# A seventh place for expert weights, expert loops written out, and weight loads sent when their place is free

## The chip, the cores and the metric

The kernel runs on one core of one Trainium2 chip. The metric is the device time of one execution in microseconds, the median of the runs. A core has TensorE (matrix products), VectorE, ScalarE, GpSimd (here also the sender of indirect DMAs), SyncE (the sender of plain DMAs) and 16 DMA engines that all senders share. In the profile PE is TensorE, PEld its weight load, DVE VectorE, ACT ScalarE, POOL GpSimd, SP SyncE; SPq is SyncE's sequencer.

## The reference

One decoder layer on 4 x 512 tokens of width 512, in float32, cut to its steps:

```python
x = layernorm(x + attn(x))        # gated recurrence: q, v, gate projections, a scan over tokens, output projection
x = layernorm(x + token_expert(x))# 4 experts chosen by token id: silu(x Wg') * (x Wu') Wd', all three from ctx_2048
x = layernorm(x + moe(x))         # 64 experts, the 8 best per token, at most 128 tokens per expert

def moe(x):                                        # T = 2048 tokens, E = 64, K = 8, H = 512, I = 192, CAP = 128
    w, sel = top_k(softmax(x @ gate_w.T), K); w = w / sum(w)
    xin[e] = the first CAP tokens (in order) that chose e
    h = silu(xin @ wg) * (xin @ wu)                # per expert, [128, 192]
    out = h @ wd                                   # per expert, [128, 512]
    y[token] += w * out[e, slot]                   # for every token and chosen expert
```

## The kernel before

**Stages.** The recurrence runs first (to about 230 us), then the second layer in 19 tiles of 128 tokens (`tile`, to about 410 us; a tile is sorted to one of the four experts), then the lists of tokens per expert, then the 64 experts as 32 pairs q, then the last sums and the last layernorm.

**A pair.** Two experts s = 0, 1 with 128 rows each. GpSimd gathers the rows from DRAM (`x2_d`) into `xin` (`gather`, L1536) four pairs ahead (U = 4), TensorE transposes them (`rows_in`, L794), multiplies by gate and up weights (`gate_up`, L809), transposes the hidden rows (L818) and multiplies by the down weights (L832, L836). ScalarE scales the rows into one of two pairs of `obuf` (L1392). GpSimd adds them in DRAM into one of two sums `y_d` by an indirect DMA with accumulation (L1563); an add into a sum is sent only when the one before it into that sum has landed (`before_add`).

**Splitting.** Gate and up products run as three passes, high x high, high x low, low x high: ScalarE copies a half of a pair's weights (s = 0 or 1) in rounded form to a high buffer (`w_high`, L1363), VectorE subtracts it to give the low part in `parts` (`w_low`, L1090). There are four high buffers, two halves for each of two pairs in turn (`xres_r`, `yn_r`, `z_hi`, `z_lo`).

**Places.** The weights of a pair are 2304 KB: two up halves of 768 KB (`load_up`, L424), a down part of 512 KB (`load_down`, L427) and a rest of 256 KB in `wrest` (`load_rest`, L430). `raw` has RING = 6 places; pair q lies at `place(q)` = (q + 4) mod 6. The gathered rows of pairs 0, 1, 2 mod 4 lie in `gateT`, which the recurrence used for its gates; those of 3 mod 4 in `yT`, with the SiLU and the hidden rows.

**The order of loads** is written out by hand on SyncE, which sends in order and waits in order. Pairs 0 and 1 are loaded at the start of the second stage, pairs 2 to 5 as the second stage's experts finish (their weights lie in the first four places), each behind the landing of the one before; the lists (`chosen`) are fetched behind the first half of the last of them. From then on `load_turn` sends the ups of pair q + 1 and the down of pair q. It waits for the place to be free (`up3_done`, `dn3_done`), for the load of the same kind four pairs earlier to have landed (they share a semaphore), and, when `paced`, for the landing of the second load back in the stream (`landed`, L513). So two loads are under way at a time.

**Loops.** TensorE runs pairs 4 to 27 in a loop of twelve pairs, the other engines in loops of four pairs (`Fori`); addresses and semaphore values in them come from registers.

Of the kernel before, what the change touches and what calls it, by code (L numbers as in the profile page):

```python
# [41 lines left out]
RING = 6  # L42
# [8 lines left out]
RAW = max(RING * WRING, NB * BLOCK)  # L51
assert S == D and XE == 4 and XE * BLOCK <= (RING - 2) * WRING and BLOCK == WRING and NS == NT + XE - 1 and RING == XE + 2
# [50 lines left out]
def decoder_kernel(nc, blocks_h, x_h, wq_h, wv_h, wg_h, wo_h, par_h, tid_h, gwT_h, wffn_h, const_h, tri_h, out_h):  # L103
    with ExitStack() as ctx:
# [58 lines left out]
        def place(q):  # L163

            return ((q + RING - 2) % RING) * WRING

# [4 lines left out]

        TURNS = RING // math.gcd(RING, U)
        assert (NP - 2 * U) % (U * TURNS) == 0

        def weights_at(t, q, at, n):
            return t[:, bass.ds(place(q) + at, n)]
# [7 lines left out]
        yT = sb("yT", [P, KD, S])  # L184
        gateT = sb("gateT", [P, 2 * KD * S])
# [5 lines left out]
        with nc.sbuf_tensor("z_raw", [P, KD, S], F32) as z_raw:  # L191
            pass
        z_lo = sb("z_lo", [P, KD, S], F32R)
        z_hi = sb("z_hi", [P, KD, S], F32R)
        blank = z_raw[:, :, :].rearrange("p k s -> p (k s)")[:, 0:EROW]
# [54 lines left out]
        yTf = yT[:, :, :].rearrange("p k s -> p (k s)")  # L250
        xin = [[gateT[:, (2 * u + s) * EROW:(2 * u + s + 1) * EROW] for s in range(2)] for u in range(3)]
        xin.append([yTf[:, s * EROW:(s + 1) * EROW] for s in range(2)])
# [3 lines left out]
        zf = [z[:, :, :].rearrange("p k s -> p (k s)") for z in (z_hi, z_lo)]  # L256
        whi = [[xres_r[:, 0:WUP], yn_r[:, 0:WUP]], [zf[s][:, 0:WUP] for s in range(2)]]
        rest = yTf[:, 2 * EROW:]
        sg = rest[:, 0:2 * FI].rearrange("p (s f) -> p s f", s=2)
        hb = rest[:, 2 * FI:2 * FI + 3 * P]  # L260
        hT = sb("hT", [P, 3 * P])
        obuf = sb("obuf", [P, 2, 2, D])
        assert WUP <= KD * D and 2 * EROW + 2 * FI + 3 * P <= KD * S


        yodd = raw[:, 0:NT * D].rearrange("p (t d) -> p t d", t=NT)
        ysum = raw[:, NT * D:2 * NT * D].rearrange("p (t d) -> p t d", t=NT)
# [91 lines left out]
        assert [place(q) for q in range(NP - U, NP)] == [(n + 2) * WRING for n in range(U)] and NT * D == 2 * WRING  # L359
# [27 lines left out]
        def _(sp):  # L387
# [87 lines left out]
            with sp.Fori(1, (NS - 1) // 2) as i:  # L475
# [13 lines left out]
            for e in range(XE):  # L489
                q = e + 2  # L490
# [82 lines left out]
        def _(pe):  # L573
# [223 lines left out]
            def gate_up(q, u):  # L797
                for s in range(2):
                    for n, (xp, hi) in enumerate(((1, True), (1, False), (0, True))):
# [7 lines left out]
                        for k in range(KD):  # L807
                            w = whi[u % 2][s][:, k * 2 * FI:(k + 1) * 2 * FI] if hi else weights_at(parts, q, s * WUP + k * 2 * FI, 2 * FI)
# [4 lines left out]
            def pair(q, u, turn, r):  # L813

# [5 lines left out]
                if not static or q + 1 < NP:  # L820
                    gate_up(q + 1, (u + 1) % U)
# [12 lines left out]
                for s in range(2):  # L834
                    h0, h1 = s * FR, (s + 1) * FR
                    nc.tensor.matmul(PB[5 + s][:, :], hT[h0:h1, 2 * P:3 * P], wrest[h0:h1, rest_at(r)],  # L836
# [36 lines left out]
        def _(dve):  # L873
# [214 lines left out]
            def w_low(q, u, s):  # L1088
                dve.wait_ge(wh3_made, 2 * q + s + 1)
                V.tensor_tensor(weights_at(parts, q, s * WUP, WUP), weights_at(raw, q, s * WUP, WUP), whi[u % 2][s],  # L1090
# [78 lines left out]
            def pair(q, u, turn):  # L1169
# [4 lines left out]
                if not static or q + 2 < NP:  # L1174
                    w_low(q + 2, (u + 2) % U, 0)
                if not static or q + 1 < NP:
                    hidden(q + 1, (u + 1) % U)
                if not static or q + 2 < NP:
                    rows_low3(q + 2)
                    w_low(q + 2, (u + 2) % U, 1)  # L1180
# [23 lines left out]
            with dve.Fori(1, NP // U - 1) as i:  # L1204
                for u in range(U):
                    pair(i * U + u, u, i)
            for u in range(U):
                pair(NP - U + u, u, NP // U - 1)
# [21 lines left out]
        def _(act_):  # L1230
# [145 lines left out]
            def pair(q, u, turn):  # L1376
# [3 lines left out]
                for s in range(2):  # L1380
                    if not static or q + 2 < NP:
                        w_high(q + 2, (u + 2) % U, turn + (u + 2) // U, s)
# [13 lines left out]
            for q in range(2):  # L1396
                w_high(q, q, 0, 0)
                w_high(q, q, 0, 1)
# [229 lines left out]
```

## Time and profile before

| | |
|---|---|
| median of 3 runs | 799.4 us (797.76 to 802.92) |
| profiled execution | 798.15 us, span 796.3 us |
| mean granted TensorE clock | 0.933 |
| busy: PE, DVE, ACT, POOL | 671.9 (84%), 476.5 (60%), 337.9 (42%), 422.1 (53%) us |
| DMA | 175.50 MB, mean 220 GB/s; q1 (plain) 44.8%, q0 (indirect) 23.4% of 16 engines |
| longest parts of the chain | DMA into raw from wffn_h 20%, PE L719 13%, PE L594 11%, DMA into wrest 10% |

The span is the time from the first to the last instruction in the trace. Busy time is an average over stages that have different limits, so the views by stretch say more. The DMA share is the mean busy share of the 16 engines; packets of two queues may overlap on one engine, so it can pass 1. In the chain of waits a step is followed back to what released it.

### The profile page before, as it was taken

The numbers are of one execution on the slowest core, as the hardware profiler recorded it, in microseconds if no ns is written. First come the engines' busy times: TensorE is split into PE (matmuls) and PEld (weight loads), VectorE is DVE, ScalarE is ACT, GpSimd is POOL, SyncE is SP. The second block draws the span as 40 slices with busy tenths as digits, with TensorE's granted clock in tenths as the row PEclk, the third lists the DMA queues.
The fourth block names the chain that finished last, engine by engine and source line by source line (L and its number), as shares of the span: only waits on it lengthen the run. The fifth ranks groups of instructions, "written<-read, shape, count | busy, mean of one in ns | idle before, by whom it ended". The sixth has DMA issues, their size and how long they took to land.

```text
span 796.3 us, 11797 instructions
## 1 busy us (share of the span) xinstructions
PE 671.9 (84%) x3232; PEld 521.8 (66%) x3233; DVE 476.5 (60%) x1118; ACT 337.9 (42%) x492; POOL 422.1 (53%) x483
## 2 busy tenths in 40 slices
PE   4999999898929999999815999999998799878455
PEld 3778778677717888888714777777667566657122
DVE  5455445466623656566626988987876777754016
ACT  4132322233522334333330677676764565554105
POOL 1020322325440666766664488888886587666305
PEclk9999999999969999999955999999998999998778
DMA  9960300305137334434983899999999999998787
GB/s 357 370 232 0 132 28 14 146 1 209 56 122 275 109 107 140 137 126 137 306 276 111 315 325 328 341 315 291 297 326 322 297 338 351 345 301 230 140 293 269
DMA packets 80118, 175.50 MB, mean 220 GB/s; under 512 B 7624, under 2 KB 8142, under 8 KB 78544
## 3 DMA queue, kind: packets, MB, share of 16 engines
q1 hardware_dynamic: 60816, 125.78, 44.8%
q0 software_dynamic: 19264, 49.24, 23.4%
q8 instruction: 21, 0.34, 0.2%
q14 instruction: 17, 0.14, 0.1%
HBM read 130.54 MB, written 46.17 MB: 222 GB/s over the span
## 4 chain that ended last, share of the span: by engine, by line
DMA 41%; PE 37%; issue 6%; DVE 5%; POOL 5%; ACT 2%; SPq 2%; POOLq 0%; ACTq 0%; DVEq 0%
DMA raw<-wffn_h 20%; PE pb L719 13%; PE pb L594 11%; DMA wrest<-wffn_h 10%; DMA y_d<-obuf,idx 5%; PE pb L629 3%; DMA raw<-y_d 3%; PE pb L809 2%; PE pb L741 2%; DMA par<-par_h 1%; PE pb L863 1%; PE pb L708 1%; POOL rstC L1438 1%; PE pb L735 1%; POOL xs_d L1451 1%
## 5 line engine op out<-in xcount | busy, mean ns | idle before, releaser
L594 PE MATMUL pb<-parts 128*128 128x512 f32 x576 | 140.1, 400 | 13.6 <-ACT parts L1303 10.1
L594 PEld LDWEIGHTS pb<-parts 128*128 128x128 f32 x576 | 109.1, 192 | 37.3 <-ACT parts L1303 9.8
L1563 POOL DMA_INDIRECT y_d<-obuf,idx x64 | 111.1, 1736 | 35.8 <-issue 22.4
L719 PE MATMUL pb<-parts,z_hi 128*128 x456 | 113.6, 405 | 3.6 <-issue 2.2
L719 PEld LDWEIGHTS pb<-parts,z_hi 128*128 128x128 f32 x456 | 86.3, 192 | 24.8 <-issue 6.0
L1536 POOL DMA_INDIRECT gateT<-x_d,idx x48 | 67.3, 1401 | 53.7 <-issue 42.4
L1392 ACT ACTIVATE obuf<-pb,wgt 128x512 f32<-128x512 f32 x64 | 41.6, 693 | 51.8 <-PE pb L836 36.3
L832 PE MATMUL pb<-raw,hT 128*128 128x512 f32 x128 | 61.8, 605 | 1.3 <-ACT hT L1379 1.3
L809 PE MATMUL pb<-parts,x_r 128*128 128x384 f32 x256 | 58.4, 352 | 0.0
L809 PEld LDWEIGHTS pb<-parts,x_r 128*128 128x128 f32 x256 | 48.6, 199 | 0.0
L1368 ACT ACTIVATE x_r<-pb 128x512 fp32r<-128x512 f32 x64 | 34.9, 598 | 26.5 <-PE pb L794 25.2
L879 DVE TENSOR_TENSOR parts<-raw,parts 128x2048 fp32r<-128x2048 f32 (+1 forms) x12 | 27.3, 2285 | 28.4 <-ACT parts L1303 25.9
L1156 DVE TENSOR_TENSOR x_r<-pb,x_r 128x512 fp32r<-128x512 f32 x64 | 41.3, 685 | 2.2 <-ACT x_r L1368 2.2
L1437 POOL TENSOR_TENSOR rstE<-mvE,eps 128x1 f32<-128x1 f32 x16 | 5.0, 311 | 69.2 <-DVE mvE L1001 69.0
L1090 DVE TENSOR_TENSOR parts<-raw,z_hi 128x1536 f32 (+1 forms) x16 | 28.1, 1758 | 22.4 <-ACT z_hi L1363 22.4
L818 PEld LDWEIGHTS pb<-cst,yT 128*128 128x128 f32 x96 | 10.3, 146 | 46.5 <-DVE yT L1166 32.4
L1502 POOL TENSOR_TENSOR pw<-ebase,d 128x8 f32<-128x8 f32 x19 | 31.6, 1662 | 11.9 <-DVE d L1062 11.8
L818 PE MATMUL pb<-cst,yT 128*128 128x128 f32 x96 | 18.4, 303 | 22.0 <-DVE yT L1166 22.0
L1262 ACT ACTIVATE x1row<-xres,rstE 128x512 f32<-128x512 f32 x16 | 13.0, 815 | 54.7 <-POOL rstE L1439 54.7
L836 PE MATMUL pb<-wrest,hT 64*128 64x512 f32 x128 | 36.1, 641 | 0.0
L1029 DVE TENSOR_TENSOR z_raw<-z_raw,pb 128x512 f32<-128x512 f32 x19 | 13.1, 688 | 35.5 <-ACT z_raw L1327 35.5
L1090 DVE TENSOR_TENSOR parts<-raw,xres_r 128x1536 f32 (+1 forms) x16 | 28.2, 1760 | 10.3 <-ACT xres_r L1363 10.1
(180 smaller groups left out, 1455.9 us busy)
## 6 DMA issues: line engine op xcount, KB each, us to landing
raw<-wffn_h SPq DMA_DIRECT2D x64, 768.0 KB, 7.0
raw<-wffn_h SPq DMA_DIRECT2D x32, 512.0 KB, 6.7
raw<-blocks_h SPq DMA_DIRECT2D x8, 1024.0 KB, 6.4
wrest<-wffn_h SPq DMA_DIRECT2D x32, 256.0 KB, 6.9
raw<-y_d SPq DMA_DIRECT2D x16, 512.0 KB, 6.1
xs_d<-z_raw SPq DMA_DIRECT2D x1, 4902.0 KB, 29.7
ubuf<-xs_d SPq DMA_DIRECT2D x19, 258.0 KB, 2.7
yT<-xs_d SPq DMA_DIRECT2D x19, 256.0 KB, 2.8
```

The costliest lines, as they stand in the source:

```text
L594: last = nc.tensor.matmul(bank[:, :], w[wp][:, k, m * P:(m + 1) * P], parts[:, bass.ds((b % 2) * BLOCK + xp + k * S, S)], start=(n + k == ...
L719: last = nc.tensor.matmul(bank[:, :], rows[xp][:, k * P:(k + 1) * P], parts[:, bass.ds(e * BLOCK + wp + k * D, D)], start=(n + k == 0), st ...
L809: last = nc.tensor.matmul(PB[2 + s][:, 0:2 * FI], x3[xp][:, s, k * P:(k + 1) * P], w, start=(n + k == 0), stop=(n == 2 and k == KD - 1))
L832: nc.tensor.matmul(PB[5 + s][:, :], hT[:, s * P:(s + 1) * P], weights_at(raw, q, 2 * WUP + s * D, D), start=True, stop=False)
L836: nc.tensor.matmul(PB[5 + s][:, :], hT[h0:h1, 2 * P:3 * P], wrest[h0:h1, rest_at(r)], start=False, stop=True).then_inc(dn3_done, 1)
L1090: V.tensor_tensor(weights_at(parts, q, s * WUP, WUP), weights_at(raw, q, s * WUP, WUP), whi[u % 2][s], ALU.subtract).then_inc(wl3_made, 1)
L1156: V.tensor_tensor(x3[0][:, s, :], PB[s][:, :], x3[1][:, s, :], ALU.subtract).then_inc(xl3_made, 1)
L1368: A.activation(x3[1][:, s, :], PB[s][:, :], ACT.Copy).then_inc(xh3_made, 1)
L1392: A.activation(obuf[:, u % 2, s, :], PB[5 + s][:, :], ACT.Copy, scale=wgt[:, u, s:s + 1]).then_inc(o_made, 1)
L1502: O.tensor_tensor(pw8[:, :], ebase[:, :], d8[:, :], ALU.pow).then_inc(pw_made, 1)
L1536: O.indirect_dma_start(xin[u][s], None, x2_d, bass.IndirectOffsetOnAxis(idx3[:, u, s:s + 1], 0), bounds_check=T + P - 1, oob_is_err=True). ...
L1563: O.indirect_dma_start(y_d[y], bass.IndirectOffsetOnAxis(idx4[:, u, s:s + 1], 0), obuf[:, u % 2, s, :], None, bounds_check=T + P - 1, oob_ ...
```

## The change

- RING is 7. The seventh place is `gateT`, with a low part of its own (`gate_parts`). `place(q)` is (q + 4) mod 7. The gathered rows move from `gateT` to `yTf` and `z_rawf`, two pairs in each; SiLU and hidden rows move to the last quarters of `xres` and `yn`.
- The high buffers are three (`xres_r`, `yn_r`, `z_hi`), taken in turn by half; `w_high` waits for the half that used its buffer three halves ago.
- Pair 2 is loaded after the second stage's row loads 3 to 6; pairs 3 to 6 follow the ends of its experts.
- `load_turn` is never paced.
- All pairs are written out on all five engines.
- The last sums use places 1 to 4 of `raw` in place of 0 to 3.

```diff
-RING = 6
+RING = 7
...
         def place(q):
-            return ((q + RING - 2) % RING) * WRING
+            return ((q + RING - 3) % RING) * WRING
...
         def weights_at(t, q, at, n):
-            return t[:, bass.ds(place(q) + at, n)]
+            if place(q) == RAW:
+                return (gateT if t is raw else gate_parts)[:, at:at + n]
+            return t[:, place(q) + at:place(q) + at + n]
...
-        xin = [[gateT[:, (2 * u + s) * EROW:(2 * u + s + 1) * EROW] for s in range(2)] for u in range(3)]
-        xin.append([yTf[:, s * EROW:(s + 1) * EROW] for s in range(2)])
+        rows_of = [yTf, z_rawf]
+        xin = [[rows_of[u // 2][:, (2 * (u % 2) + s) * EROW:(2 * (u % 2) + s + 1) * EROW] for s in range(2)] for u in range(U)]
...
-        whi = [[xres_r[:, 0:WUP], yn_r[:, 0:WUP]], [zf[s][:, 0:WUP] for s in range(2)]]
+        whi = [xres_r[:, 0:WUP], yn_r[:, 0:WUP], z_hi[:, :, :].rearrange("p k s -> p (k s)")[:, 0:WUP]]
+        def high_of(n, s):
+            return whi[(2 * n + s) % 3]
...
+            load_tiles(1)
+            load_tiles(2)
+            load_pair(2)
+            with sp.Fori(3, (NS - 1) // 2) as i:
+                load_tiles(i)
...
             for e in range(XE):
-                q = e + 2
+                q = e + 3
...
             for q in range(RING, 2 * U):
-                load_turn(q, q % U, q // U, q > RING)
-            with sp.Fori(2, NP // U - 1) as i:
-                for u in range(U):
-                    load_turn(i * U + u, u, i)
-            for q in range(NP - U, NP):
-                load_turn(q, q % U, q // U)
+                load_turn(q, q % U, q // U, False)
+            for q in range(2 * U, NP):
+                load_turn(q, q % U, q // U, False)
...
-            for u in range(U):
-                pair(u, u, 0, u)
-            with pe.Fori(0, (NP - 2 * U) // (U * TURNS)) as i:
-                for n in range(U * TURNS):
-                    pair(i * (U * TURNS) + U + n, n % U, i * TURNS + 1 + n // U, (U + n) % RING)
-            for u in range(U):
-                pair(NP - U + u, u, NP // U - 1, (NP - U + u) % RING)
+            for q in range(NP):
+                pair(q, q, q // U)
...
-            def w_high(q, u, turn, s):
-                act_.wait_ge(wgu_l[u][s], 16 * (turn + 1))
-                wait_past(act_, up3_done, 2 * (q - 2) + s + 1)
-                A.activation(whi[u % 2][s], weights_at(raw, q, s * WUP, WUP), ACT.Copy).then_inc(wh3_made, 1)
+            def w_high(q, n, turn, s):
+                act_.wait_ge(wgu_l[n % U][s], 16 * (turn + 1))
+                wait_past(act_, up3_done, 2 * q + s - 2)
+                A.activation(high_of(n, s), weights_at(raw, q, s * WUP, WUP), ACT.Copy).then_inc(wh3_made, 1)
...
-            for q in range(2):
-                w_high(q, q, 0, 0)
-                w_high(q, q, 0, 1)
+            w_high(0, 0, 0, 0)
+            w_high(0, 0, 0, 1)
+            w_high(1, 1, 0, 0)
...
             rows_high3(1)
+            w_high(1, 1, 0, 1)
```

SyncE at the start of the second stage; L424, L427 and L430 before (L434, L437, L440 after) are the four loads of a pair, `yT<-xs_d` the row load of a tile, `ubuf<-xs_d` its residual. Before, behind the two pairs:

```order
L424 DMA raw<-wffn_h 128x3x512 x2
L427 DMA raw<-wffn_h 128x2x512
L430 DMA wrest<-wffn_h 128x512
L475 UNCONDITIONAL_BRANCH
L475 ISA
L459 ISA [waits tx_done]
L459 DMA yT<-xs_d 128x512
```

and now, at the end of the second group of tile loads:

```order
L469 DMA yTf<-xs_d 128x512 [waits tx_done]
L475 DMA ubuf<-xs_d 128x516 [waits id2_made,r2_made]
L434 DMA gateT<-wffn_h 128x3x512 x2
L437 DMA gateT<-wffn_h 128x2x512
L440 DMA wrest<-wffn_h 128x512
L495 UNCONDITIONAL_BRANCH
L495 ISA
L469 ISA [waits tx_done]
L469 DMA yTf<-xs_d 128x512
```

The loads of pair 2 now stand between the tile loads of the second stage, ahead of the row load of tile 7.

SyncE in the expert stage, two turns of the stream; `wgu_l`, `wd_l`, `wr_l` count landed loads (up half, down, rest; the number is the pair mod 4), `up3_done` and `dn3_done` free a place. Before:

```order
L424 DMA raw<-wffn_h 128x3x512 [waits wgu_l0_0,wgu_l3_1,up3_done]
L424 DMA raw<-wffn_h 128x3x512 [waits wgu_l0_1,wr_l2,wd_l2,up3_done]
L427 DMA raw<-wffn_h 128x2x512 [waits dn3_done,wgu_l0_0,wr_l3,wd_l3]
L430 DMA wrest<-wffn_h 128x512
```

and now:

```order
L434 DMA gateT<-wffn_h 128x3x512 [waits wgu_l1_0,up3_done]
L434 DMA gateT<-wffn_h 128x3x512 [waits wgu_l1_1,up3_done]
L437 DMA raw<-wffn_h 128x2x512 [waits dn3_done,wr_l0,wd_l0]
L440 DMA wrest<-wffn_h 128x512
L434 DMA raw<-wffn_h 128x3x512 [waits wgu_l2_0,up3_done]
L434 DMA raw<-wffn_h 128x3x512 [waits wgu_l2_1,up3_done]
L437 DMA gateT<-wffn_h 128x2x512 [waits dn3_done,wr_l1,wd_l1]
L440 DMA wrest<-wffn_h 128x512
```

The second landing that each load waited for is gone; the free place and the load of the same kind four pairs earlier are still waited for.

ScalarE at the start of the expert stage; L1363 (now L1371) are the high copies, L1368 (L1376) the row copies, L1374 (L1382) the SiLUs, L1379 (L1388) the copy of the transposed hidden rows. Before:

```order
L1363 ACTIVATE xres_r<-raw 128x1536 [waits wgu_l0_0,rt_done]
L1363 ACTIVATE yn_r<-raw 128x1536 [waits wgu_l0_1]
L1363 ACTIVATE z_hi<-raw 128x1536 [waits wgu_l1_0]
L1363 ACTIVATE z_lo<-raw 128x1536 [waits wgu_l1_1]
L1368 ACTIVATE x_r<-pb 128x512 [waits scaty_2,tx3_done,scaty_1,scaty_0]
L1368 ACTIVATE x_r<-pb 128x512 [waits tx3_done]
L1374 ACTIVATE yT<-pb 128x192 [waits up3_done] x2
L1368 ACTIVATE x_r<-pb 128x512 [waits tx3_done] x2
L1379 ACTIVATE hT<-pb 128x384 [waits ta3_done]
```

and now:

```order
L1371 ACTIVATE z_hi<-raw 128x1536 [waits wgu_l1_0]
L1376 ACTIVATE x_r<-pb 128x512 [waits scaty_2,tx3_done,scaty_1,scaty_0]
L1376 ACTIVATE x_r<-pb 128x512 [waits tx3_done]
L1382 ACTIVATE xres<-pb 128x192 [waits up3_done] x2
L1376 ACTIVATE x_r<-pb 128x512 [waits tx3_done] x2
L1371 ACTIVATE xres_r<-raw 128x1536 [waits up3_done,wgu_l1_1]
L1388 ACTIVATE hT<-pb 128x384 [waits ta3_done]
```

The high copy for the second half of pair 1 moves behind the SiLUs of pair 0 and the row copies of pair 1, and gains a wait for a finished half.

## Rows read from the trace of the kernel before

**Rows 1.** Windows by stage, core 0: stretch, its length, busy us (instructions) per engine, PEclk, DMA share, GB/s

```profile
436.00:455.00 19.00, 18.79 (x107) 15.95 (x106) 17.50 (x39) 12.79 (x20) 7.61 (x7) 0.97 0.82 280
455.00:525.00 70.00, 70.00 (x368) 52.17 (x367) 62.03 (x146) 47.74 (x72) 57.47 (x41) 1.00 1.06 332
525.00:575.00 50.00, 47.23 (x249) 36.05 (x249) 40.07 (x102) 33.33 (x51) 43.72 (x27) 1.00 1.02 299
...
605.00:645.00 40.00, 30.16 (x146) 22.75 (x143) 26.61 (x61) 21.15 (x33) 24.69 (x17) 0.91 1.01 307
645.00:695.00 50.00, 45.04 (x230) 34.26 (x229) 38.59 (x92) 30.11 (x47) 38.47 (x26) 0.97 1.07 348
695.00:730.00 35.00, 27.63 (x131) 21.32 (x131) 20.73 (x43) 18.19 (x29) 21.80 (x15) 0.91 1.01 302
```

**Rows 2.** Chain of waits, 440 to 760 us: start, us, what

```profile
457.55 6.57 DMA wrest<-wffn_h
464.38 8.04 DMA raw<-wffn_h
...
694.63 8.59 DMA y_d<-obuf,idx
```

**Rows 3.** Waits, 440 to 745 us: engine, line, what it waited for, us, times, longest

```profile
PE pb L818 <- DVE yT L1166: 22.0, 12, 4.3
```

**Rows 4.** Waits of SyncE's queue, 440 to 745 us

```profile
SPq L513 <- DMA raw<-wffn_h: 101.2, 37, 4.8
```

**Rows 5.** DMA, 436 to 730 us: queues, then issues with median us to landing

```profile
q1 hardware_dynamic: 31606, 61.33, 58.0%
q0 software_dynamic: 12805, 32.10, 44.6%
...
y_d<-obuf,idx POOLq DMA_INDIRECT x58, 7.1
```

**Rows 6.** Line L818 on TensorE, 455 to 530 us: min/median/max ns, first and last start

```profile
L818 PE MATMUL pb<-cst,yT x27: 272/273/332, 456.9 to 525.2; 128*128 128x128 f32 x27
```

**Rows 7.** Timeline, 277 to 291 us: start, us, engine, line, operation

```profile
278.00 0.33 SPq L459 DMA_DIRECT2D yT<-xs_d  x1
...
290.49 0.60 PE L708 MATMUL pb<-cst,yT 128*128 128x128 f32 x4
```

**Rows 8.** The page's DMA issues: count, KB each, median us to landing

```profile
yT<-xs_d SPq DMA_DIRECT2D x19, 256.0 KB, 2.8
```

**Rows 9.** DMA issues, 525 to 575 us

```profile
raw<-wffn_h SPq DMA_DIRECT2D x7, 768.0 KB, 8.9
```

**Rows 10.** DMA, 645 to 695 us: queue and issues

```profile
q1 hardware_dynamic: 6230, 12.10, 64.2%
...
raw<-wffn_h SPq DMA_DIRECT2D x11, 768.0 KB, 6.4
...
y_d<-obuf,idx POOLq DMA_INDIRECT x11, 6.8
```

**Rows 11.** DMA queues, first 40 us

```profile
q1 hardware_dynamic: 5392, 14.51, 97.8%
```

**Rows 12.** DMA queues, 440 to 565 us: code loads

```profile
q8 instruction: 6, 0.10, 0.3%
```

**Rows 13.** Timeline, 439 to 445 us

```profile
439.27 1.09 ACT L1368 ACTIVATE x_r<-pb 128x512 fp32r<-128x512 f32 x2
...
440.83 1.48 ACT L1363 ACTIVATE xres_r<-raw 128x1536 fp32r<-128x1536 f32 x1
...
441.11 1.75 DVE L1090 TENSOR_TENSOR parts<-raw,z_lo 128x1536 fp32r<-128x1536 f32 x1
...
443.04 0.86 PE L809 MATMUL pb<-parts,x_r 128*128 128x384 f32 x4
```

**Rows 14.** Timeline of GpSimd, first and last add of s = 0

```profile
455.17 1.64 POOL L1563 DMA_INDIRECT y_d<-obuf,idx  x1 [0.20 <-issue]
...
745.60 1.55 POOL L1563 DMA_INDIRECT y_d<-obuf,idx  x1 [2.44 <-DMA y_d<-obuf,idx]
```

More of the change, by code:

```diff
@@ L50 @@
 WRING = 2 * WUP + 2 * D
-RAW = max(RING * WRING, NB * BLOCK)
-assert S == D and XE == 4 and XE * BLOCK <= (RING - 2) * WRING and BLOCK == WRING and NS == NT + XE - 1 and RING == XE + 2
+RAW = NB * BLOCK
+assert S == D and XE == 4 and BLOCK == WRING and NS == NT + XE - 1 and RING == XE + 3 and (RING - 1) * WRING == RAW
 NEG = -3.0e38
@@ L183, in decoder_kernel @@
         states = sb("states", [P, S])
-        yT = sb("yT", [P, KD, S])
-        gateT = sb("gateT", [P, 2 * KD * S])
+        yTf = sb("yTf", [P, U * EROW])
+        yT = yTf[:, 0:KD * S].rearrange("p (k s) -> p k s", k=KD)
+        with nc.sbuf_tensor("gateT", [P, WRING], F32) as gateT:
+            pass
+        gate_parts = sb("gate_parts", [P, WRING], F32R)
+        assert 2 * KD * S == WRING and U * EROW >= KD * S
         with nc.sbuf_tensor("yn", [P, KD, D], F32) as yn:
@@ L190, in decoder_kernel @@
         tri = ubuf[:, 0, 0:M_N]
[L191 removed]
+        with nc.sbuf_tensor("z_rawf", [P, U * EROW], F32) as z_rawf:
             pass
[L193 removed]
+        z_raw = z_rawf[:, 0:KD * S].rearrange("p (k s) -> p k s", k=KD)
+        z_lo = sb("z_lof", [P, U * EROW], F32R)[:, 0:KD * S].rearrange("p (k s) -> p k s", k=KD)
         z_hi = sb("z_hi", [P, KD, S], F32R)
[L195 removed]
+        blank = z_rawf[:, 0:EROW]
         rbuf = xres
@@ L358, in decoder_kernel @@
         OT = NT // 8
-        assert [place(q) for q in range(NP - U, NP)] == [(n + 2) * WRING for n in range(U)] and NT * D == 2 * WRING
+        assert [place(q) for q in range(NP - U, NP)] == [n * WRING for n in (4, 5, 6, 0)] and NT * D == 2 * WRING
         PT = 8
@@ L474, in _, with load_tiles @@
             load_pair(1)
-            with sp.Fori(1, (NS - 1) // 2) as i:
+            def load_tiles(i):
                 load_rows(2 * i + 1, 1)
@@ L811, in gate_up, with pair @@
                     last.then_inc(up3_done, 1)
-            def pair(q, u, turn, r):
+            def pair(q, n, turn):
+                u = n % U
                 static = isinstance(q, int)
@@ L1167, in hidden, with pair @@
                                            PB[2 + s][:, FI + P:2 * FI], ALU.mult, ALU.mult).then_inc(h_made, 1)
-            def pair(q, u, turn):
+            def pair(q, n, turn):
+                u = n % U
                 static = isinstance(q, int)
@@ L1203, in _ @@
                 pair(u, u, 0)
[L1204 to L1208, printed above, removed]
+            for q in range(U, NP):
+                pair(q, q, q // U)
             ch.clear()
@@ L1374, in silu3, with pair @@
                 A.activation(sg[:, s, :], PB[2 + s][:, 0:FI], ACT.Silu).then_inc(sg_made, 1)
-            def pair(q, u, turn):
+            def pair(q, n, turn):
+                u = n % U
                 static = isinstance(q, int)
@@ L1381, in pair @@
                     if not static or q + 2 < NP:
-                        w_high(q + 2, (u + 2) % U, turn + (u + 2) // U, s)
+                        w_high(q + 2, n + 2, turn + (u + 2) // U, s)
                     if not static or q + 1 < NP:
@@ L1404, in _ @@
             rows_high3(1)
+            w_high(1, 1, 0, 1)
             for u in range(U):
                 pair(u, u, 0)
-            with act_.Fori(1, NP // U - 1) as i:
-                for u in range(U):
-                    pair(i * U + u, u, i)
-            for u in range(U):
-                pair(NP - U + u, u, NP // U - 1)
+            for q in range(U, NP):
+                pair(q, q, q // U)
             for t in range(NT):
@@ L1543, in weights @@
                     pool.wait_ge(xin_l[u][s], 16 * (turn + 1))
-                rows, first = (gateT, 2 * u * EROW) if u < 3 else (yTf, 0)
+                rows, first = rows_of[u // 2], 2 * (u % 2) * EROW
                 O.tensor_tensor(wgt[:, u, :], ebase[:, 0:2], rows[:, bass.ds(first + D + 2 * q, 2, EROW + 1)],
@@ L1569, in _ @@
                 weights(q, q, 0)
-            for u in range(U):
-                pair(u, u, 0)
-            with pool.Fori(1, NP // U - 1) as i:
-                for u in range(U):
-                    pair(i * U + u, u, i)
-            for u in range(U):
-                pair(NP - U + u, u, NP // U - 1)
+            for q in range(NP):
+                pair(q, q % U, q // U)
             ch.clear()
```

31 lines of the change are left out of this document (13 added, 18 removed).

## The prediction

> **What bounds the kernel now.** I read the windows by stage first, to see which resource is full where. From 455 us to 730 us, the stretch in which the expert pairs run, the 16 DMA engines stand at a share of 1.01 to 1.07 in every stretch, while TensorE is full only at the beginning: 70.00 us of 70 in 455:525, but 30.16 of 40 in 605:645 and 27.63 of 35 in 695:730 [rows 1]. A share above 1 means that packets of two queues overlap on an engine. Then the chain of waits, to see what the end hangs on: from 457 us it is load after load of expert weights, each one sent when an earlier one has landed [rows 2]. The waits agree. TensorE stands still for 22.0 us in all at the transposes of the hidden rows (L818), which come late through VectorE and ScalarE because a weight half has not landed [rows 3]. And the sender, SyncE, waits 101.2 us at L513, the line in `landed`, for earlier loads into `raw` [rows 4].
>
> So two questions decide: how much engine time the weights need, and whether the engines have gaps that the waiting sender leaves.
>
> The engine time comes from the queues between 436 us (first load of the expert stage) and 730 us (the last has landed), 294 us [rows 5]. The weights (q1) take 58.0%: 170.5 us for 26 pairs, 6.56 us per pair. Gathers and adds (q0) take 44.6%: 131 us for 58 adds, that is 29 pairs, 4.5 us per pair. Together 11.1 us of work per pair, 10.8 us at the summed share of 1.03. TensorE needs 8.5 us per pair: 27 transposes, three a pair, from 456.9 to 525.2 us are eight periods of 68.3 us together [rows 6]. TensorE starts with six pairs in memory, uses up that lead at about 2 us a pair and is then paced by DMA.
>
> **The seventh place.** It lets one more pair be loaded ahead of 436 us, so 25 instead of 26 pairs share the full stretch. The load is moved to about 278 us, when the second stage uses the engines little; there 6.56 us of work lie beside TensorE's tiles. What is queued behind it on SyncE and on its queue is the row load of tile 7, sent at 278.00 us and needed by the transposes at 290.49 us [rows 7]: 12.5 us of room, against 6.6 us to move the pair and 2.8 us for a row load by itself [rows 8]. I cost that at nothing; without the cover it would be a microsecond or two of one tile. The loads that follow the end of each of the second stage's four experts stay four pairs, and the lists are fetched behind the same one of them. Gain: 6.56 / 1.03 = **6.4 us**. It is a gain only because DMA work, not TensorE, sets the pace at the end.
>
> **Loads sent when their place is free.** In the old order a load k waits for load k-2, so two are under way. The gain is what the engines leave idle because of that. The best long stretches reach a share of 1.07 under the old rule; 455:525 has 1.06, 525:575 1.02, 605:645 1.01, 695:730 1.01 [rows 1]. The gap to 1.07 is 0.7 + 2.5 + 2.4 + 2.1 = 7.7 us of work, 7.2 us of time. One bound is nothing: in 525:575 a load took 8.9 us to land against 6.4 us in 645:695 [rows 9, 10], so there the transfers themselves were slow, and a load sent earlier would land no earlier if it is the slow packets that count. The other bound is about 10 us, if an unbroken queue also lifts the good stretches by 0.01. That a single queue with many loads sent at once fills the engines is shown by the first 40 us: 97.8% with nothing beside it [rows 11]; with adds and gathers beside it and two loads under way, 436:455 had 0.82, most of which is TensorE not having freed a place yet, and that stays. I take **5 us**, nearer to 7.2 than to 0, since a load has dead time in which it moves nothing: 2.8 us for 256 KB [rows 8], of which the moving at the pair's rate is 6.56 x 256 / 2304 = 0.7 us. Two loads of 768 KB at a time can hardly cover the pauses between the adds.
>
> **Loops written out.** Registers and branches go from five engines. None of them but SyncE's DMA queue is on the chain from 457 us, so I cost the removal at nothing; it may give TensorE's feeders a tenth of a microsecond per pair, which DMA pacing hides. What is added is code: TensorE's loop of twelve pairs was fetched once, now all 32 pairs are. In 440:565 six packets of 16 KB on q8 took 0.3% of the engines [rows 12], 0.003 x 16 x 125 / 6 = 1.0 us of one engine each. At that rate the stretch 565 to 712 us, which has none now, gets about seven: 7 us of a single engine, 0.4 us if they are spread over 16, up to 7 us if they all fall on one engine on which every load waits. I take **0.5 us lost**. TensorE was full in 455:525 with these packets coming, so the fetch itself starves nobody.
>
> **Three high buffers in place of four.** The wait of `w_high` becomes one half stricter, but the half it waits for is the one whose SiLU stands just ahead of it on ScalarE, so it adds no wait in the steady order. At the start it does: the copy for the second half of pair 1 moves behind two SiLUs and four row copies. In the trace ScalarE would have it from 440.4 to 441.9 us; VectorE took that half up at 441.11 us and TensorE needed its low part at 443.04 us [rows 13]. VectorE begins 0.8 us later and ends at about 443.65 us, so TensorE waits **0.6 us**, once. The other moves of buffers (row tiles, SiLU and hidden rows, the places of the last sums) change addresses, not order.
>
> **Sum.** The profiled execution took 798.15 us (span 796.3): -6.4 - 5 + 0.5 + 0.6 = -10.3 us, 787.9 us. The median of the runs shown is 799.4 us, 1.25 us above it; on that basis I forecast 789.1, say **789 us**, 1.3% faster. With the bounds of the unknown costs the case runs from 784 (10 us from sending early) to 794.
>
> **Rivals.**
> *Only the place counts.* Sending earlier gives nothing, because the slowest engine's packets, not unsent loads, make the shares of 1.01; the 8.9 us landings speak for it, the 1.07 stretches under the same rule against it. -6.4 + 1.1 = -5.3: 794 us.
> *The engines fill better than any row shows*, 1.09 from 455 us on: -13.6 for place and gap, and 275 x 0.02 / 1.09 = 5 us more: 781 us. Little speaks for it; more is out of reach, as 11.1 us of work per pair can't come down to TensorE's 8.5 us at such shares.
> *Slower: the adds fall behind the deeper queue.* An add into one of the two sums may be sent only when the last add into that sum has landed. Adds go from 455.17 us (pair 0) to 745.60 us (pair 31): 9.37 us per pair [rows 14], landing in 7.1 us [rows 5] plus half a microsecond until the next is sent. If four pairs of loads under way instead of two loads make an add land in more than 8.9 us, this chain sets the pace; at 9.5 us, 31 x (10.0 - 9.37) = 20 us: 819 us. For it: single adds already land in 8.6 us [rows 2]. Against it: in 645:695, where weights hold 64.2% of the engines, adds land in 6.8 us, sooner than the 7.1 us of the whole [rows 5, 10]. The Trainium skill bears on this (DMA: Bandwidth & Descriptors, section Queues, rings and completion order): an engine goes round its queues packet by packet. By that rule an add's packet stands behind one packet of weights however many are queued, and this rival would cost nothing; the 6.8 us agree.
>
> **How the numbers follow.** A measurement of this kernel can tell about 1% from no change, that is 8 us. Forecast (784 to 794): 0.52, of which 0.44 below 791.4. Only the place: 0.23, of which 0.03 below. Better filling: 0.10. Slower: 0.15. Faster by over 1%: 0.57; within 1%: 0.26; slower by over 1%: 0.17, with 0.02 from places that misfire in ways not seen here. The range 780 to 803 leaves out most of the slower rival and half of the better filling, about 0.18.
>
> **What the profile after would show.** The place: a load into `gateT` at about 278 us, no stall of TensorE near 290 us, and 25 loads of pairs after 436 us. Sending early: no waits of SyncE at the old `landed`, shares of 1.05 or more throughout 455 to 720 us, up to four pairs under way, and so landings of weights of 20 us and more; TensorE's waits at the transposes of the hidden rows down from 22.0 us to about 12. Adds still landing in 7 to 8 us. Code: about seven more q8 packets. I would be wrong if adds land in 9 us or more, if shares stay at 1.03 with loads queued, or if TensorE's waits stay near 22 us.

## The result, and the profile after

The changed kernel took 777.79 us (median of four runs, 774.62 to 779.55), the kernel before 798.81 beside it: ratio 0.9723, 95% interval 0.9673 to 0.9773. I had forecast 789 us with a range from 780 to 803. The sign was right, the gain of 21 us was twice the forecast, and the time lies below the range. Ratios here and below leave out single runs over 1.5% above the fastest of their kernel, which the medians count.

The span of the profiled execution (772.7 us) is 23.6 us shorter than the one of before. TensorE's transposes of the hidden rows go from 431.0 us (pair 0) to 714.5 us (pair 31), before from 439.9 to 738.1: 8.9 us came ahead of the pairs, 14.7 us within them.

Windows by stage of the changed kernel, with the columns of [rows 1]:

```profile
436.00:455.00 19.00, 19.00 (x105) 14.53 (x104) 17.29 (x42) 13.71 (x22) 10.60 (x8) 1.00 0.96 295
455.00:525.00 70.00, 67.11 (x350) 50.15 (x349) 56.10 (x139) 44.58 (x67) 59.15 (x38) 1.00 1.07 345
525.00:575.00 50.00, 46.51 (x242) 34.03 (x242) 39.63 (x96) 32.51 (x51) 43.87 (x27) 1.00 1.07 341
...
605.00:645.00 40.00, 37.71 (x198) 28.51 (x198) 31.81 (x83) 24.35 (x37) 34.75 (x22) 1.00 1.07 341
645.00:695.00 50.00, 45.25 (x234) 32.94 (x232) 36.82 (x88) 32.91 (x50) 43.66 (x28) 1.00 1.06 338
695.00:730.00 35.00, 22.75 (x101) 14.43 (x101) 11.61 (x23) 13.37 (x23) 22.73 (x14) 0.87 0.70 106
```

The shares rose as forecast, to 1.06 and 1.07. The last column rose much more: in 525:575 from 299 to 341 GB/s, 14% more bytes for 5% more share, in 605:645 from 307 to 341 [rows 1]. The engines not only had fewer gaps; more bytes went through them in the time that they were "busy".

Queues and issues of the changed kernel, 436 to 710 us (against [rows 5, 9, 10, 12]):

```profile
q1 hardware_dynamic: 29539, 57.29, 57.9%
q0 software_dynamic: 12567, 31.36, 45.2%
q8 instruction: 11, 0.18, 0.3%
...
raw<-wffn_h SPq DMA_DIRECT2D x39, 768.0 KB, 17.9
...
wrest<-wffn_h SPq DMA_DIRECT2D x25, 256.0 KB, 16.3
...
y_d<-obuf,idx POOLq DMA_INDIRECT x58, 7.7
```

25 pairs are loaded in this stretch. A load of 768 KB into `raw` takes 17.9 us to land, as several are queued, where it took 7.3 us before (436 to 730 us):

```profile
raw<-wffn_h SPq DMA_DIRECT2D x52, 768.0 KB, 7.3
```

An add takes 7.7 us instead of 7.1. By the rule that the prediction took from the Trainium skill (DMA: Bandwidth & Descriptors, section Queues, rings and completion order) a deeper queue of weights costs the adds nothing; 0.6 us more for an add, against 10.6 us more for a load, comes near it.

Waits of TensorE and of SyncE's queue (436 to 725 and 436 to 730 us), which answer to [rows 3, 4], and of ScalarE:

```profile
PE pb L808 <- DMA z_rawf<-x_d,idx: 10.8, 15, 1.3
PE pb L808 <- DMA yTf<-x_d,idx: 5.0, 8, 1.6
...
SPq L550 <- PE pb L850: 27.4, 8, 4.7
SPq L434 <- PE pb L823: 26.3, 20, 2.4
...
ACT obuf L1401 <- DMA y_d<-obuf,idx: 73.0, 46, 3.2
```

No matmul of TensorE waits for weights any more; where the prediction left about 12 us at the transposes of the hidden rows, none is left, and TensorE waits 15.8 us for gathered rows. SyncE's loads wait for places, not for landings. ScalarE waits 73.0 us for adds, and the chain of waits, which hung on loads [rows 2], now hangs on one add after another:

```profile
457.83 7.93 DMA y_d<-obuf,idx
467.46 7.62 DMA y_d<-obuf,idx
...
683.94 7.64 DMA y_d<-obuf,idx
```

From 457.83 to 683.94 us are 24 pairs at 9.42 us each. An add takes only 7.7 us of that. What fills the rest shows on GpSimd, which sends them (timeline, with the idle time ahead of each in brackets):

```profile
559.53 1.64 POOL L1570 DMA_INDIRECT y_d<-obuf,idx  x1 [0.21 <-DMA y_d<-obuf,idx]
561.48 1.59 POOL L1570 DMA_INDIRECT y_d<-obuf,idx  x1 [0.31 <-issue]
563.38 1.75 POOL L1543 DMA_INDIRECT yTf<-x_d,idx  x1 [0.30 <-issue]
565.43 1.05 POOL L1543 DMA_INDIRECT yTf<-x_d,idx  x1 [0.30 <-issue]
566.51 2.00 POOL L1552 TENSOR_TENSOR wgt<-ebase,z_rawf 128x2 f32<-128x2 f32 x1
568.71 1.65 POOL L1570 DMA_INDIRECT y_d<-obuf,idx  x1 [0.20 <-issue]
```

Two adds, two gathers and the power follow without a gap (the power is the operation on 128x2 elements that makes `wgt`, the factors by which ScalarE scales the rows of a later pair): GpSimd's round of 9.2 us here, 9.4 in the mean, is as long as a pair. That makes it the candidate for the new bound, which the experiments below test; [rows 1] already showed how near it was: 57.47 us of 70 in 455:525.

### The profile page after: what moved, and what is told of

Read it like the earlier page. It is cut to its first block, busy times and chain, and to the rows that moved or that the text cites. A ratio compares the mean times of both kernels' runs of the same rounds, so it can differ in the third digit from the quotient of the medians.

```text
span 772.7 us, 10893 instructions
## 1 busy us (share of the span) xinstructions
PE 661.1 (86%) x3232; PEld 511.1 (66%) x3233; DVE 471.3 (61%) x1118; ACT 336.9 (44%) x492; POOL 439.2 (57%) x483
## 4 chain that ended last, share of the span: by engine, by line
DMA 39%; PE 35%; issue 10%; POOL 6%; DVE 6%; ACT 3%; POOLq 1%; SPq 1%; DVEq 0%; ACTq 0%
DMA y_d<-obuf,idx 30%; PE pb L733 13%; PE pb L608 11%; PE pb L643 3%; DMA raw<-y_d 3%; DMA raw<-wffn_h 2%; PE pb L755 2%; DMA par<-par_h 1%; PE pb L873 1%; PE pb L722 1%; POOL y_d L1570 1%; POOL rstC L1445 1%; DMA wrest<-wffn_h 1%; PE pb L749 1%; POOL xs_d L1458 1%
## 5 line engine op out<-in xcount | busy, mean ns | idle before, releaser
L1543 POOL DMA_INDIRECT yTf<-x_d,idx x32 | 46.5, 1452 | 27.5 <-issue 16.2
L846 PE MATMUL pb<-raw,hT 128*128 128x512 f32 x108 | 52.2, 605 | 1.3 <-ACT hT L1388 1.3
L1543 POOL DMA_INDIRECT z_rawf<-x_d,idx x32 | 46.7, 1460 | 11.3 <-issue 9.4
L823 PE MATMUL pb<-parts,x_r 128*128 128x384 f32 x216 | 47.2, 340 | 0.4 <-DVE parts L1100 0.4
L1376 ACT ACTIVATE x_r<-pb 128x512 fp32r<-128x512 f32 x64 | 35.2, 613 | 21.9 <-PE pb L808 21.3
L1100 DVE TENSOR_TENSOR parts<-raw,xres_r 128x1536 fp32r<-128x1536 f32 x19 | 33.3, 1753 | 13.6 <-ACT xres_r L1371 13.6
L1100 DVE TENSOR_TENSOR parts<-raw,z_hi 128x1536 fp32r<-128x1536 f32 x18 | 31.6, 1753 | 16.4 <-ACT z_hi L1371 16.4
L823 PE MATMUL pb<-xres_r,x_r 128*128 128x384 f32 x176 | 39.9, 349 | 0.0
L1100 DVE TENSOR_TENSOR parts<-raw,yn_r 128x1536 fp32r<-128x1536 f32 x17 | 29.8, 1753 | 13.8 <-ACT yn_r L1371 13.8
L823 PE MATMUL pb<-yn_r,x_r 128*128 128x384 f32 x168 | 37.3, 344 | 0.0
L823 PE MATMUL pb<-z_hi,x_r 128*128 128x384 f32 x168 | 37.0, 341 | 0.0
## 6 DMA issues: line engine op xcount, KB each, us to landing
wrest<-wffn_h SPq DMA_DIRECT2D x32, 256.0 KB, 15.8
```

What stands on the lines that cost most here:

```text
L823: last = nc.tensor.matmul(PB[2 + s][:, 0:2 * FI], x3[xp][:, s, k * P:(k + 1) * P], w, start=(n + k == 0), stop=(n == 2 and k == KD - 1))
L846: nc.tensor.matmul(PB[5 + s][:, :], hT[:, s * P:(s + 1) * P], weights_at(raw, q, 2 * WUP + s * D, D), start=True, stop=False)
L1376: A.activation(x3[1][:, s, :], PB[s][:, :], ACT.Copy).then_inc(xh3_made, 1)
L1543: O.indirect_dma_start(xin[u][s], None, x2_d, bass.IndirectOffsetOnAxis(idx3[:, u, s:s + 1], 0), bounds_check=T + P - 1, oob_is_err=True). ...
```

## The experiments

Ratios are to the kernel before in the same session (its medians there 796 to 799 us), with 95% intervals.

| kernel | median us | ratio |
|---|---|---|
| changed kernel again (c_after) | 779.31 | 0.9749 (0.969 to 0.9809) |
| paced again, seven places (e_paced) | 789.07 | 0.9909 (0.9866 to 0.9952) |
| six of seven places, free (e_six) | 779.89 | 0.9821 (0.9741 to 0.99) |
| before, only unpaced (e_unpaced) | 781.93 | 0.9839 (0.9763 to 0.9914) |
| before, only written out (e_unroll) | 794.35 | 0.9954 (0.9912 to 0.9997) |
| three loads under way (e_pace3) | 777.63 | 0.9698 (0.9615 to 0.9782) |
| four loads under way (e_pace4) | 778.47 | 0.974 (0.9681 to 0.98) |
| power left out for pairs 4 to 31 (e_nowgt) | 769.66 | 0.9647 (0.9586 to 0.9709) |
| power between the gathers (e_wgtmid) | 773.13 | 0.9685 (0.9634 to 0.9737) |
| the same again (c_wgtmid) | 772.37 | 0.9664 (0.9588 to 0.9741) |
| the same, six places (e_six_mid) | 776.72 | 0.9717 (0.9643 to 0.9791) |

"Paced" is the old rule, where a load waits until the load two before it has landed; "free" is the new one, where it waits for its place alone.

**One part at a time.** The kernel before once more, and three kernels with one part of the change undone or done alone:

> The kernel before once more, unchanged, for its trace. If the stretches of low DMA share (1.01 to 1.02 in 525:575, 605:645 and 695:730) belong to the kernel, they stand at the same places again with packets of over 1 us; if they are chance, they stand elsewhere or are absent at the same time of about 798 us. If the 8.9 us by which the kernel after reaches its first pair earlier is chance, the first transposes of hidden rows come well before 439.9 us here; if not, within 1 or 2 us of it.

It took 803.34 us (one run), and its shares in 455:575 were 1.02 and 1.01 with 298 and 309 GB/s: the low rates are there again, now in 455:525 as well.

```diff
-                load_turn(q, q % U, q // U, False)
+                load_turn(q, q % U, q // U, True)
```

> The kernel after, but each weight load waits again for the second load back to land. Theory 1 (the engines' idle time under pacing was the cost): what is left is the place and whatever the layout gives ahead of the pairs, 6 to 15 us below before, 784 to 793 us, with DMA shares back at 1.01 to 1.05. Theory 2 (written-out code, not the loads, gives the time): it stays within 3 us of the kernel after, 775 to 781 us.

```diff
+SIX = 6
...
-            load_pair(2)
...
-                q = e + 3
+                q = e + 2
...
-                        sp.wait_ge(up3_done, 2 * (q + 1 - RING) + s + 1)
+                        sp.wait_ge(up3_done, 2 * (q + 1 - SIX) + s + 1)
...
-                sp.wait_ge(dn3_done, 2 * (q - RING) + 2)
+                sp.wait_ge(dn3_done, 2 * (q - SIX) + 2)
...
```

> The kernel after, but only six places are in use at a time: pair 2 is loaded when the second stage's experts finish, and a load waits for the pair six back. If the seventh place is worth its 6.4 us of engine time, 783 to 786 us. If GpSimd's cycle of 9.4 us per pair, or the adds, are the limit of the kernel after, one pair less ahead costs little: 777 to 780 us.

```diff
-            def load_turn(q, u, turn, paced=True):
+            def load_turn(q, u, turn, paced=False):
...
-                load_turn(q, q % U, q // U, q > RING)
+                load_turn(q, q % U, q // U)
```

> The kernel before with its six places and its loops, only the waits for the second load back are gone. If pacing is the main cost, 785 to 790 us (the 5 to 10 us sized in the prediction, or more), with shares of 1.06 and above; if sending early alone gives nothing, 797 to 801 us; if the adds fall behind the deeper queue, over 805 us with adds landing in 9 us or more.

The old rule put back into the changed kernel costs some 11 us; taken out of the kernel before, alone, it gains some 13. So free loads are the largest part, and larger than the 5 us of the prediction. The loops of all five engines written out, alone:

> The kernel before with nothing changed but that all loops over pairs are written out: six places, each load still waiting for the load two before it. The changed kernel with that wait put back (seven places, written out) took 789 us beside 796. First theory: written-out loops are worth nothing, and those 7 us are the seventh place; 794 to 799 us here. Rival: the written-out loops brought them, 787 to 791 us.

A gain of about 4 us, at the edge of the first theory's range, and its interval just leaves out nothing. The chain of waits of this kernel (start, us, what) shows one place where it comes from:

```profile
476.25 7.54 DMA wrest<-wffn_h
...
483.80 0.03 SPq L513
...
483.86 8.99 DMA raw<-wffn_h
```

The load lands at 483.79 us and the next one is on its way 0.07 us later. In the kernel before the load of 457.55 us lands at 464.12 and its successor starts at 464.38 [rows 2], 0.26 us, in which SyncE goes through L513 and the instructions of L424 that stand ahead of the load. Over all loads between 470 and 700 us the median from the last landing to the next issue is 0.33 us before and 0.08 us here. That the other four engines' loops gave none of the 4 us is not shown by itself; none of them was written out alone.

**The two by two.** To size the terms without the scatter between sessions, four written-out kernels side by side (the kernels e_unroll, e_paced, e_six and the changed kernel again):

> One of four kernels with all loops written out, side by side: six or seven places, and loads that wait for the one two before them (paced) or only for their place (free). This one: six places, paced. Expected 793 to 797 us beside 797 to 799 of the kernel before.

> Seven places, paced. If the place is worth the 6.4 us of the prediction wherever the loads set the end, 787 to 789 us; if 3 to 4 us, as the earlier ratios of 0.9954 and 0.9909 say, 790 to 792.

> Six places, free. If pacing alone costs what the two kernels with seven places differ by, 11 to 13 us, and the two edits add up: 781 to 783 us. If GpSimd's round of 9.4 us hides part of the place's worth once the loads are free, this kernel comes within 1 to 2 us of the one with seven places: 778 to 780.

> Seven places, free: the changed kernel. Expected 777 to 779 us. The worth of the place is its distance to six places free, the worth of free loads its distance to seven places paced; 11 to 13 us for the latter is expected by the theory of slow packets, 7 us or less by the reading of the shares alone.

| | six places | seven places |
|---|---|---|
| paced | 796.81 us, 0.9948 (0.9909 to 0.9987) | 788.14 us, 0.9869 (0.9833 to 0.9905) |
| free | 780.12 us, 0.9756 (0.9715 to 0.9798) | 778.27 us, 0.9753 (0.9713 to 0.9794) |

With ratios times the 798.84 us of before: writing out 4.2 us (2.0 by the medians); the place 6.3 us under pacing (8.7 by the medians), 0.2 us with free loads (1.9); free loads 15.3 us with six places, 9.3 us with seven. Each ratio is uncertain by 0.004, 3 us; the distance between 15.3 and 9.3 is at the edge of what that can tell, but 16.7 and 9.9 by the medians say the same. As measured, the place and the free loads don't add up: either leaves less for the other. One thing stands against reading the table as two changes alone: the kernel with six places, paced, has the buffers of the kernel before, the other three those of the changed kernel (three high buffers, gathered rows moved), so the 6.3 and the 15.3 us hold that move as well. Windows of the paced kernel with six places:

```profile
455.00:525.00 70.00, 66.94 (x352) 49.86 (x351) 58.31 (x140) 46.09 (x70) 59.77 (x37) 1.00 1.04 312
525.00:575.00 50.00, 47.20 (x247) 35.76 (x245) 37.90 (x95) 30.43 (x47) 42.63 (x28) 1.00 1.04 314
```

**Why free loads gave so much: slow packets beside the gaps.** The single packets of the trace between 455 and 690 us tell it. A 2 KB packet of weights usually takes 0.084 to 0.098 us, one of a gather or an add 0.178 us. Counted below is the time beyond that of all packets over 0.2 us (weights) or 0.25 us (the others), divided by 16 engines:

```
kernel                     us per engine lost in slow packets   time with no weights packet on any engine
before                     10.4                                 5.7%
before, again              14.8                                 4.6%
f_six_paced                13.9                                 4.4%
f_seven_paced              12.4                                 3.2%
three under way (e_pace3)   2.2                                 0.5%
four under way (e_pace4)    0.5                                 0.5%
after                       0.5                                 0.1%
f_six_free                  0.4                                 0.0%
f_seven_free                0.4                                 0.1%
```

A paced queue shows packets of up to 1 to 3 us on both queues; a free one nearly none. A slow packet counts as busy, so it raises the share and lowers the bytes.

The slow packets are not the whole difference. Between 455 and 690 us the packets of f_seven_paced took 54.9% (weights) and 48.4% (gathers and adds) of the engines' time for 45.88 and 27.90 MB, those of f_seven_free 60.9% and 45.5% for 52.26 and 27.87 MB. At the free kernel's time per byte the paced kernel's bytes would have taken 99.0% in place of 103.3%: 4.3 points, 10 us of the 235, went into longer packets. The other 3.1 points, 7 us, is time that the free kernel fills and the paced one doesn't, the gap that the prediction had priced at 7.2 us. With six places the two are 12 and 8 us. Both went together in every run, so no run says what either gives alone.

Whether it is the wait for a landing as such or how little is queued:

```diff
-                            landed(up_l, 0, u, turn)
+                            landed(wd_l, -2, u, turn)
+                            landed(wr_l, -2, u, turn)
...
-                            landed(wd_l, -1, u, turn)
-                            landed(wr_l, -1, u, turn)
+                            landed(gate_l, 0, u, turn)
...
-                    landed(gate_l, 1, u, turn)
+                    landed(up_l, 0, u, turn)
...
-                load_turn(q, q % U, q // U, False)
+                load_turn(q, q % U, q // U, True)
```

These are the lines for four under way; for three, each of these waits is for the load one place later in the stream.

> The changed kernel with waits for landings put back, but each load of a pair from the ninth on waits for the load four before it, not two before it. With two under way the time was 789 us, with no such wait 778. First theory: packets take long and engines stand idle only where the queue of weights runs nearly empty; with four loads under way it doesn't, and the time is that of the changed kernel, 776 to 780 us, with no packet of weights over 0.6 us in the middle of the pairs. Rival: any wait for a landing leaves the queue with pauses and slow packets, 784 to 790 us.

> The changed kernel with each load of a pair from the ninth on waiting for the load three before it. Two under way gave 789 us, four gave 778 and no wait 778 to 779. If what matters is that the queue never runs empty between two loads, three are enough: 776 to 781 us, and packets of weights over 0.6 us are gone from the middle of the pairs. If packets grow slow by how little is queued, it lies between: 782 to 786 us, with slow packets left.

Three under way are enough: the time is that of free loads. Windows of the kernel with three:

```profile
455.00:525.00 70.00, 66.94 (x351) 49.62 (x350) 57.62 (x139) 45.18 (x69) 59.18 (x37) 1.00 1.07 341
525.00:575.00 50.00, 46.43 (x244) 35.18 (x244) 38.03 (x96) 31.44 (x48) 42.99 (x27) 1.00 1.06 338
```

So it is how little is queued, not the wait as such: with three or four under way slow packets and gaps are both gone. Why a packet becomes slow on a queue that nearly runs empty, the runs don't show.

**What bounds the changed kernel.** Does GpSimd's round set the pace, or is it only as long as the DMA engines need? Once more the changed kernel, and two with a shorter round:

> The changed kernel once more, beside three variants of it. Expected: 777 us, 775 to 780, as before. It also tells how much of the earlier start of the pairs holds: the transposes of the hidden rows of pair 0 began at 431.0 us in its first trace, at 439.9 and 436.4 us in two traces of the kernel before. If the start is 434 us or later here, several of those microseconds were chance.

```diff
+                if q >= U:
+                    pool.wait_ge(wgt_made, q)
+                    pool.sem_inc(wgt_made, 1)
+                    return
```

> The changed kernel with GpSimd's power (wgt, 128x2) left out for the pairs 4 to 31, which use the numbers of the pairs 0 to 3 in its place. In the trace of the changed kernel GpSimd has no gap between pairs: two adds, two gathers and this operation, 2.00 us each time, make a round of 9.3 to 9.4 us. First theory, GpSimd's round sets the pace in the middle of the pairs: a round falls by up to 2 us and stays above what the loads allow, which end near 695 us in the changed kernel; 3 to 8 us less than the changed kernel, 769 to 774 us. Second theory, the DMA engines set it and GpSimd is merely as long as they are: the time stays within 2 us of the changed kernel, 775 to 779 us, and GpSimd shows gaps of 2 us instead.

```diff
                 for s in range(2):
+                    if s == 1 and qw is not None:
+                        weights(qw, qw % U, tw)
                     O.indirect_dma_start(xin[u][s], None, x2_d, ...
...
-                    gather(q + U, u)
-                if not static or q + 2 < NP:
+                    gather(q + U, u, q + 2, turn + (u + 2) // U)
+                elif q + 2 < NP:
```

> The changed kernel with the same work, but GpSimd's power stands between the two gathers of a pair instead of behind them. In the trace of the changed kernel it starts while VectorE's subtraction of 128x1536 runs and takes 2.00 us; in the kernel before it often took 0.74 us. If it is the overlap with that subtraction that stretches it, and the new place avoids it, a round is 1.2 us shorter: 2 to 5 us less than the changed kernel by the theory that GpSimd sets the pace, no difference by the theory that the DMA engines do. If it meets the other subtraction in its new place, it stays at 2.00 us and nothing changes under either.

769.66 and 773.13 us beside 779.31: 9.7 and 6.2 us less by the medians, 8.1 and 5.1 by the ratios. That is the upper end of what the first theory said or a little above it, and outside the second; c_wgtmid below bears out the smaller of the two. So GpSimd's round did set the pace. Without the power GpSimd has gaps, and its longest waits are for the add before and for ScalarE's rows (455 to 690 us):

```profile
POOL y_d L1574 <- DMA y_d<-obuf,idx: 16.5, 11, 2.2
POOL y_d L1574 <- ACT obuf L1401: 13.3, 11, 1.6
```

With the power in its new place it takes 0.73 us, where it took 1.9 us in the mean (by line, 455 to 700 us, first of that kernel, then of the changed one):

```profile
L1554 POOL TENSOR_TENSOR wgt<-ebase,yTf 128x2 f32<-128x2 f32 x14 | 10.2, 729 | 0.4
```

```profile
L1552 POOL TENSOR_TENSOR wgt<-ebase,yTf 128x2 f32<-128x2 f32 x14 | 26.8, 1916 | 0.3
```

Nothing but its place changed. In the changed kernel it started at 566.51 us, inside a subtraction of VectorE, and ended at 568.51:

```profile
566.16 1.75 DVE L1100 TENSOR_TENSOR gate_parts<-gateT,xres_r 128x1536 fp32r<-128x1536 f32 x1
```

That is 0.60 us after VectorE's end at 567.91. It is no chance of this one: between 455 and 700 us of the kernel before, nine powers start inside a subtraction and take 1.31 to 2.16 us, and each ends 0.59 us after the subtraction's end; the 16 others take 0.73 or 0.74 us. So the power waits for it. The Trainium skill (SBUF — State Buffer, section SBUF: two separate sides) says that GpSimd shares a pair of ports with VectorE, which whichever of a GpSimd operation and a VectorE operation with two inputs in SBUF starts first holds for the whole instruction, while the other is blocked; this subtraction has two inputs in SBUF, and 2.00 us beside it and 0.73 us clear of it agree.

Does the place count again with this round?

> The changed kernel with GpSimd's power between the two gathers, once more. 773.1 us beside 779.3 of the changed kernel in its first session; expected 771 to 776.

> The same with only six of the seven places in use, so 26 in place of 25 pairs' loads after the start of the pairs. In the changed kernel, with GpSimd's round of 9.4 us in the way, six places took 779.9 us against 777.8 to 779.3 with seven: the place was worth one to three. First theory: with that round shortened the loads set the end, and the place is worth the engine time of a pair's loads, 6 us: 778 to 781 us. Rival: it is worth as little as before, 773 to 776 us.

776.72 against 772.37 us: 4.4 us for the place, between the two theories, where it was 0.2 to 1.9 with GpSimd's long round. The intervals of the two overlap, so that it counts again is likely and not certain. The last load lands at 709.2 us with six places and at 700.5 with seven. The kernel with the power between the gathers beats both kernels, 0.9664 to 0.9685 of before.

## Why the prediction was wrong, step by step

**The bound** was read rightly: loads set the pace of the kernel before, as the kernels that touch only the loads show.

**Loads sent when their place is free: the step that failed.** I sized the term by the gap between shares, 1.01 to 1.06 against 1.07, 5 us with a bound of 10. It measured 9.3 us behind the seventh place and 15.3 us without it. The gap was there, 7 to 8 us of the engines' time; what the term has no price for is the 10 to 12 us that went into longer packets. That of some 17 us of the engines' time only 9.3 show in the kernel's time behind the seventh place fits GpSimd's round, which takes over there; it is not shown by itself. A share counts a slow packet as busy. That slow transfers might be the limit I did weigh, but as the bound at nothing ("a load sent earlier would land no earlier if it is the slow packets that count"). It is the reverse: the slow packets came from the short queue and went with it. The column beside the shares said so: 299 and 307 GB/s at shares of 1.02 and 1.01, 348 at 1.07 [rows 1]. The Trainium skill (Perfetto Trace Analysis, section Identifying the Most-Contended Engine) advises HBM utilization instead of occupancy for DMA, since 16 engines make occupancy misleading. That the share misleads is borne out by 299 against 341 GB/s in the same stretch, at shares of 1.02 and 1.07.

**Loops written out** I costed at nothing, with SyncE's DMA queue named as the one exception on the chain, and no price put on it. It measured 4.2 us while loads wait for landings (2.0 by the medians beside it, 4.3 by those of e_unroll's session); 0.26 us per step stood in [rows 2]. With free loads, written-out loops and the moved buffers together gain 2 us by medians of one session (781.93 to 779.89, e_unpaced to e_six), which is not told apart from nothing.

**The seventh place**: 6.4 us forecast, 6.3 measured under pacing, the order in which I added. That they are so near is partly luck: the same two kernels differ by 8.7 us by their medians and by 3.6 us by the ratios of their earlier sessions (e_unroll, e_paced), and the 6.3 holds the moved buffers. Its load went into the second stage unnoticed, as forecast; the answer to [rows 7]:

```profile
274.76 0.97 SPq L434 DMA_DIRECT2D gateT<-wffn_h  x2
...
277.13 0.35 SPq L469 DMA_DIRECT2D yTf<-xs_d  x1
...
287.35 0.60 PE L722 MATMUL pb<-cst,yTf 128*128 128x128 f32 x4
```

What I missed is that it loses its worth once loads are free. The next thing late, GpSimd's round, isn't in my sum.

**Code loads**: 11 on q8 from 436 to 730 us against 7 before, four more where I had said about seven; no wait for them shows. **Three high buffers**: 0.6 us forecast, 0.36 us in the trace, once:

```profile
434.71 0.97 PE L823 MATMUL pb<-parts,x_r 128*128 128x384 f32 x4 [0.36 <-DVE parts L1100]
```

**Ahead of the pairs** I costed nothing, and the first two traces differ by 8.9 us there. In the 18 traces of this study pair 0 begins at 436.3 and 439.9 us in the kernel before and at 430.0 to 435.7 us in all others, also in three (431.0, 433.3, 435.3) that differ from it only in the loops over pairs or their loads. Much of it is thus scatter from run to run; whether a part belongs to the change stays open.

**The rivals.** The adds did become the chain, but at a landing of 7.7 us, not the 8.9 from which that rival decides, and by GpSimd's round. It capped the gain instead of turning it round. Better filling was wrong in its mechanism: shares stayed at 1.07. Only the place is out. None of the three signs by which I would have known myself wrong came, adds at 9 us, shares of 1.03 with loads queued, or waits near 22 us: they all watched for too small a gain, none for a larger one.

**The sum** as measured by the ratios, in the order of the prediction: 6.3 for the place, 9.3 for free loads, 4.2 for writing out: 19.8 us against 10.3. Of the missing 9.5 us, 4.3 are free loads, 4.2 the loops, and the rest what I had added for code and buffers.

## What to carry to other kernels

Read the bytes per second beside the DMA share: where the share is near its best and the rate is not, the packets themselves may be slow, and one more transfer under way may be worth more than the gap in the share (here two under way against three, some 10 us across two sessions). Where every load waits for a landing, what the issuing engine does between the landing and the next issue lies on the chain and has a price per load. And before adding up gains against one bound, add up the rounds of the other engines: GpSimd at 57 us of 70 was the next bound, and behind it the place was worth 0.2 to 1.9 us in place of the 6.4 that I had added.

## What the hardware showed that I had not expected

With two loads of weights under way, packets of both queues took up to 1 to 3 us in place of 0.09 and 0.18, and cost 10 to 15 us of every engine in 235; with three under way 2.2 us, with four 0.5. And a GpSimd operation on 128x2 elements takes 0.73 us clear of a subtraction of VectorE; started inside one, it ends 0.59 us after that one's end, mostly 2.00 us in all.
